# Three attention layers run as one pipeline of 48 groups

**Profile.** The page is one execution under the profiler, slowest core; times in us unless marked ns, Lnnn a source line. Parts: engine busy times, 40 slices in busy tenths (PEclk is TensorE's granted clock), DMA queues, the critical chain, the costliest instruction groups (busy, mean ns, idle before and its releaser), DMA issues. The chain is left out here.

```text
span 3160.1 us, 67582 instructions
## 1 busy us (share of the span) xinstructions
PE 3006.0 (95%) x25333; PEld 2710.6 (86%) x25333; DVE 2105.0 (67%) x3785; ACT 1376.1 (44%) x2220; POOL 579.7 (18%) x418
## 2 busy tenths in 40 slices
PE   6999999997999999976999999789999999999998
PEld 5999999996899999976999999668888888888886
DVE  5677767765588888876888888564444554566544
ACT  3454444443456656644566666342222232222221
POOL 1112221220111111110221112022222221111111
PEclk7999999998999999987999999889999999999999
DMA  5443444433444444425555555321221131111111
GB/s 166 113 110 103 106 107 110 107 93 105 128 127 125 126 126 130 126 76 148 131 129 139 136 130 129 114 99 65 74 73 53 54 126 61 54 41 52 41 41 40
DMA packets 198921, 317.05 MB, mean 100 GB/s; under 512 B 42113, under 2 KB 99585, under 8 KB 198305
## 3 DMA queue, kind: packets, MB, share of 16 engines
q1 hardware_dynamic: 198816, 315.64, 36.1%
HBM read 122.53 MB, written 41.94 MB: 52 GB/s over the span
## 5 line engine op out<-in xcount | busy, mean ns | idle before, releaser
L1572 DVE TENSOR_TENSOR mlp_act_t<-mlp_bank_u,mlp_sg 128x512 f32<-128x512 f32 x128 | 88.4, 690 | 452.9 <-ACT mlp_sg L1474 449.2
L953 DVE TENSOR_REDUCE L_top<-L_bank_s 128x4 f32<-128x512 f32 x384 | 263.6, 686 | 162.6 <-PE L_bank_s L616 158.8
L1474 ACT ACTIVATE mlp_sg<-mlp_bank_g 128x512 f32<-128x512 f32 x128 | 76.6, 598 | 628.8 <-PE mlp_bank_u L1387 628.7
L794 ACT ACTIVATE L_pth<-L_bank_t 128x512 f16<-128x512 f32 x384 | 227.7, 593 | 247.2 <-PE L_bank_t L625 247.0
L1614 POOL TENSOR_TENSOR mlp_al<-mlp_act_t,mlp_ah 128x512 fp32r<-128x512 f32 x128 | 174.8, 1365 | 856.3 <-ACT mlp_ah L1480 856.3
L799 ACT ACTIVATE L_shifted<-L_shifted,keep_lift 128x512 f32<-128x512 f32 x384 | 276.2, 719 | 122.9 <-DVE L_shifted L957 121.1
L961 DVE TENSOR_TENSOR L_ptl<-L_bank_t,L_pth 128x512 f16<-128x512 f32 x384 | 261.8, 682 | 49.0 <-ACT L_pth L794 48.9
L957 DVE TENSOR_TENSOR L_shifted<-L_bank_s,L_top 128x512 f32<-128x512 f32 x384 | 265.4, 691 | 18.3 <-DVE L_top L953 3.3
L1173 POOL TENSOR_TENSOR L_vr<-L_vf,keep_v 128x512 f32<-128x512 f32 x96 | 108.9, 1135 | 888.4 <-ACT keep_v L829 888.4
L574 PE MATMUL L_bank_a<-L_xh,L_wkh 128*128 128x256 f32 x768 | 232.1, 302 | 38.2 <-DVE L_wkl L102 24.9
L625 PE MATMUL L_bank_t<-keep_pack,L_shifted 128*128 128x128 f32 x1536 | 251.2, 287 | 13.0 <-ACT L_shifted L799 12.7
(11 more groups left out here) (266 smaller groups left out, 8741.1 us busy)
## 6 DMA issues: line engine op xcount, KB each, us to landing
L_ks<-L_kh SPq DMA_DIRECT2D x768, 64.0 KB, 2.0
L_qs<-L_qh SPq DMA_DIRECT2D x768, 64.0 KB, 2.0
L_ks<-L_kl SPq DMA_DIRECT2D x384, 64.0 KB, 2.0
L_qs<-L_ql SPq DMA_DIRECT2D x384, 64.0 KB, 2.0
resid<-L_xres SPq DMA_DIRECT2D x48, 512.0 KB, 2.9
L_xf<-resid SPq DMA_DIRECT2D x32, 512.0 KB, 3.8
L_xres<-resid SPq DMA_DIRECT2D x32, 512.0 KB, 4.1
mlp_xf<-resid SPq DMA_DIRECT2D x32, 512.0 KB, 4.6
```

The source lines that it names most:

```text
L794: nc.scalar.activation(pth[:, u % 2], bank_t[u % 2][:].rearrange("p (h j) -> p h j", h=4), ACT.Copy).then_inc(p_high, 1)
L953: nc.vector.reduce_max(top[:, u % 2, :], src, AX_X).then_inc(top_ready, 1)
```

**Old kernel.**

| what | value |
|---|---|
| median time | 3162.01 us |
| profiled execution | 3162.08 us, span 3160.1 us |
| granted TensorE clock, mean of the span | 0.968 |
| TensorE busy | 3006.0 us (95%) |
| weight load | 2710.6 us (86%) |
| VectorE busy | 2105.0 us (67%) |
| ScalarE busy | 1376.1 us (44%) |
| GpSimd busy | 579.7 us (18%) |

**Task.**

```python
x = x + _L0_cond_ref(x, cond_256, ...)           # attention, 16 heads of 32, times a coherence gate, plus a field term
x = x + _L1_cond_ref(x, mask_SxS_bk1, ...)       # masked attention, then RMS norm of its output, gain and shift
x = x + _L2_cond_ref(x, cond_256, ...)           # RMS norm, attention, residual, RMS norm, gated MLP
x = x + _L3_cond_ref(x, cond_256, ...)           # a filter and a rotation of four quarters
...
out = x @ Wq.T, x @ Wk.T, x @ Wv.T               # in each attention: projections,
attn = softmax(q @ k.T * scale)                  # per head,
out = (attn @ v) @ Wo.T
```

**Modification.** The three attention phases become one phase of 48 groups, numbered through, so that the pipeline of slots runs on over the layer's end: in the last group of a layer TensorE projects group 0 of the next one with the next layer's weights. All layers use one set of weight tiles. Each half of the next layer's weights is loaded (from ScalarE's queue) into a stage of its own and split over the old weights, in the slots named in the three tables, from the second last group of a layer to the first of the next; as before, the high part is ScalarE's and the low part VectorE's. The second layer's output norm and the third layer's input norm stand in the same groups three times (numbers 30, 31 and 32); there the third layer's norm goes to later slots. The preparation ahead of the first layer and the MLP stay as they are.

```diff
     def load(self, sp, n):
-        src = self.loads[n][0]
-        if positive(n + 1 - self.stages):
-            sp.wait_ge(self.low_done, n + 1 - self.stages)
-        sp.dma_start(self.stage[n % self.stages][:, 0:src.shape[1]], src).then_inc(self.loaded[n % self.stages], 16)
+        if self.before[n]:
+            sp.wait_ge(self.low_done, self.before[n][-1] + 1)
+        sp.dma_start(self.tile(n), self.loads[n][0]).then_inc(self.loaded[self.stage_of[n]], 16)
...
+        with ExitStack() as first_layer:
+            wh["c"], wl["c"] = (first_layer.enter_context(nc.sbuf_tensor(f"att_wc{part}", [P, CH, E], F32R)) for part in "hl")
...
+        FIRST, NEXT = 6, 8
+        kinds = [(0, n) for n in "cvo"] + [(layer, n) for layer in (1, 2) for n in "kqvo"]
+        loads = [(a[f"L{layer}_{n}"][:, m * CH // 2 * E:(m + 1) * CH // 2 * E], flat3(wh[n][:, part]), flat3(wl[n][:, part]))
+                 for layer, n in kinds for m, part in enumerate(halves)]
+        stage = [of[:].rearrange("p b e -> p (b e)"), shifted[:].rearrange("p n h j -> p (n h j)"), xres[:].rearrange("p c t -> p (c t)"),
+                 vr[:].rearrange("p b e -> p (b e)"), spare[:], tf[:].rearrange("p m c t -> p (m c t)")]
+        VR, SPARE, TF = 3, 4, 5
+        ws = Splitter(nc, hold, "att", loads, stage,
+                      [0, 1, 2, 3, 0, 1] + [SPARE, VR] + [SPARE, TF] * 6 + [TF, TF])
+        def load_at(layer, kind, m):
+            return FIRST + NEXT * (layer - 1) + 2 * "kqvo".index(kind) + m
+        LOAD_AT = {-2: {0: [("k", 0)], 2: [("k", 1)], 9: [("q", 0)], 12: [("q", 1)]}, -1: {1: [("v", 0)], 2: [("v", 1)], 7: [("o", 0)]}, 0: {4: [("o", 1)]}}
+        HIGH_AT = {-2: {7: [("k", 0)], 8: [("k", 1)], 11: [("q", 0)]}, -1: {0: [("q", 1)], 4: [("v", 0)], 5: [("v", 1)]}, 0: {3: [("o", 0)], 7: [("o", 1)]}}
+        LOW_AT = {-2: {7: [("k", 0)], 8: [("k", 1)], 11: [("q", 0)]}, -1: {1: [("q", 1)], 4: [("v", 0)], 5: [("v", 1)]}, 0: {3: [("o", 0)], 7: [("o", 1)]}}
...
+        def post(i):
+            return has(i, 0) and not (isinstance(i, int) and i < 1) and lay(i - 1) == 1
+        def pre(i):
+            return has(i, 2) and lay(i + 2) == 2
+        def fills_of(i):
+            return [("o", 0), ("o", 1), ("k", 0), ("q", 0), ("k", 1), ("q", 1)] + ([("c", 0), ("c", 1)] if lay(i + 1) == 0 else []) + [("v", 0), ("v", 1)]
+        def pieces_of(i):
+            fills = fills_of(i)
+            spans = [2, 2, 2, 2, 2, 1, 1, 1, 2, 2, 2, 1] if len(fills) == 10 else [2, 2, 2, 1, 1, 1, 1, 1, 2, 1, 1, 1]
+            pieces, at = [], 0
+            for n in spans:
+                pieces.append([(fills[m // 2], m % 2) for m in range(at, at + n)])
+                at += n
+            assert at == 2 * len(fills) and len(spans) == SLOTS
+            return pieces
...
+        def b_order(i):
+            if lay(i) == 0:
+                return ["coh", "vsum0", "ot0", "vsum1", "ot1"]
+            if post(i) and pre(i):
+                return ["post", "ot0", "pre", "ot1"]
+            return (["post"] if post(i) else []) + (["pre"] if pre(i) else []) + ["ot0", "ot1"]
...
         def iterate(eng, body):
-            body(0)
-            with eng.Fori(1, G - 2) as i:
-                body(i)
-            body(G - 2)
-            body(G - 1)
-        def has(i, ahead):
-            return not isinstance(i, int) or i + ahead < G
+            for layer in range(3):
+                lo = G * layer
+                body(lo)
+                cur[0] = layer
+                with eng.Fori(lo + 1, lo + G - 2) as i:
+                    body(i)
+                body(lo + G - 2)
+                body(lo + G - 1)
...
-                    if isinstance(p, int) and p == 0 and kind in order and kind != "o":
-                        pe.wait_ge(ws.low_done, 2 * order.index(kind) + 2)
+                    if isinstance(p, int) and p % G == 0 and m == 0:
+                        if p == 0 and kind in "cv":
+                            pe.wait_ge(ws.low_done, 2 * "cv".index(kind) + 2)
+                        if p > 0 and kind in "kqv":
+                            pe.wait_ge(ws.low_done, load_at(lay(p), kind, 1) + 1)
...
-                    pe.wait_ge(ws.low_done, len(ws.loads))
+                    pe.wait_ge(ws.low_done, FIRST)
+                if isinstance(i, int) and i in (G, 2 * G):
+                    pe.wait_ge(ws.low_done, load_at(lay(i), "o", 1) + 1)
...
+            def new_weights(i, s):
+                for n in swaps(i, s, HIGH_AT):
+                    layer, kind = kinds[n // 2]
+                    if n % 2 == 0:
+                        act.wait_ge(a_full[a_turn(0, (kind, 1))[0]], a_done(G * layer - 1, (kind, 1)))
+                    ws.high(act, n)
+                for n in swaps(i, s, LOAD_AT):
+                    if ws.stage_of[n] == VR:
+                        act.wait_ge(v_split, NB * (i + 1))
+                    if ws.stage_of[n] == TF and not [m for m in ws.before[n] if m >= FIRST]:
+                        act.wait_ge(t_split, 2 * G)
+                    ws.load(act, n)
...
-            if L1 or L2:
-                nc.vector.memset(eps[:], 1e-6).then_inc(eps_set, 1)
-            if L2:
-                add_squares(0)
-                ws.low(dve, 0)
-                norm_gains(0, k["g1"], k["b1"])
-                norm_start(0, 0)
-                norm_scale(0, xf)
-                for m in range(2):
-                    norm_end(0, xf, m)
...
+                    if s == 4 and post(i):
+                        norm_gains(0, i - 1)
+                        add_squares(norm_turn(0, i - 1))
+                    if s == 7 and post(i):
+                        norm_start(i, 0, i - 1)
+                    if s == (7 if post(i) else 4) and pre(i):
+                        norm_gains(1, i + 2)
+                        add_squares(norm_turn(1, i + 2))
+                    if s == (9 if post(i) else 7) and pre(i):
+                        norm_start(i, 1, i + 2)
+                    if s >= 10 and post(i) and not pre(i):
                         norm_add(i - 1, s - 10)
-                    if s >= 10 and L2 and has(i, 2):
-                        norm_end(i + 2, xf, s - 10)
-                    if s == 7 and L0 and has(i, 1):
+                    if s >= 10 and pre(i) and not post(i):
+                        norm_end(i + 2, s - 10)
+                    if s == 11 and pre(i) and post(i):
+                        norm_scale(1, i + 2)
+                        for m in range(2):
+                            norm_end(i + 2, m)
+                        for m in range(2):
+                            norm_add(i - 1, m)
+                    if s == 7 and has(i, 1) and lay(i + 1) == 0:
                         dve.wait_ge(a_free[0], a_done(i, ("c", 0)))
                         dve.wait_ge(a_free[1], a_done(i, ("c", 1)))
                         nc.vector.tensor_copy(tb[:], k["tanh_bias"][:, :, bass.ds(NB * (i + 1), NB)]).then_inc(tb_ready, 1)
...
-            with ExitStack() as wctx:
-                wh, wl = weight_tiles(wctx, "L0", "kqcvo")
-                k["wc2"] = wctx.enter_context(nc.sbuf_tensor("keep_wc2", [P, CH, 2 * H], F32R))
-                early = [(a["L0_" + n], flat3(wh[n]), flat3(wl[n])) for n in "kq"]
-                phase(prepare, a, early)
-                phase(attention, "L0", a["x"], scratch[0], wh, wl, {n: a["L0_" + n] for n in "cvo"})
-            for tag, src, dst in (("L1", scratch[0], scratch[1]), ("L2", scratch[1], scratch[2])):
-                with ExitStack() as wctx:
-                    wh, wl = weight_tiles(wctx, tag, "kvqo")
-                    phase(attention, tag, src, dst, wh, wl, {n: a[f"{tag}_{n}"] for n in "kqvo"})
+            wh, wl = weight_tiles(actx, "att", "kqvo")
+            k["wc2"] = shared("wc2", [P, CH, 2 * H], F32R)
+            early = [(a["L0_" + n], flat3(wh[n]), flat3(wl[n])) for n in "kq"]
+            phase(prepare, a, early)
+            phase(attention, [a["x"], scratch[0], scratch[1]], scratch[0:3], wh, wl, a)
         phase(gated_mlp, scratch[2], scratch[1], scratch[3], out, a["gate_w"], a["hid_w"], a["out_w"])
```

More of the change, by code:

```diff
@@ L343, in _, with attention @@
                 ws.low(dve, n)
[L346 to L353 removed]
+def attention(nc, hold, k, x_in, x_out, wh, wl, a):
+    ALL = 3 * G
     with ExitStack() as ctx:
         def sb(name, shape, dt=F32):
[L356 removed]
+            return ctx.enter_context(nc.sbuf_tensor(f"att_{name}", shape, dt))
         def sem(name):
[L359 removed]
+            return held(nc, hold, f"att_{name}")
         def bank(name):
[L362 to L364 removed]
+            return ctx.enter_context(nc.psum_tensor(f"att_{name}", [P, 512], F32))
         xf = sb("xf", [P, CH, T])
@@ L387, in attention @@
[L387 to L394, removed]
-        if L1 or L2:
[L396 to L401, removed]
+        tf = sb("tf", [P, 2, 2, T])
@@ new lines, in attention @@
+        th, tl = sb("th", [P, CH, T], F32R), sb("tl", [P, CH, T], F32R)
+        tb = sb("tb", [P, CH, NB])
```

(156 more changed lines are left out.)

286 lines of the change are left out of this document (114 added, 172 removed).

**Estimate beforehand.** TensorE was taken to set the pace in steady stretches and to lose time at layer boundaries. From 3162 us, 90 gained and 20 given back made 3092 us, range 3072 to 3114.

**Effect.** The edit saved 2.2% of the run time.

The changed kernel takes 3091.55 us (3090.77 to 3093.12) against 3162.03 us: 0.9775 of the time before, 95% interval 0.9759 to 0.9792, or 70.5 us less. The profiled execution took 3093.12 us, span 3091.3 us.

What follows compares the result with a forecast made beforehand.

Steps and rivals of the forecast that it cites:

- TensorE sets the pace, and the boundaries between layers leave it idle: Attention layers: TensorE busy 400.00 of 400 us in steady stretches, but idle 21.7 and 45.7 us around the two boundaries.
- The gross gain, about 90 us: Both layer boundaries: idle TensorE time of 21.7 and 45.7 us, plus 23 us for the low clock, is won back.
- The clock: Around both boundaries: mean clocks of 0.72 and 0.76 cost at most 29 us more, estimated at 23 us.
- What comes back at the first boundary, 3 us: First boundary: eight low parts of 1.22 us, 9.8 us in all, fit in VectorE's slack; 3 us allowed.
- What comes back at the second boundary, 17 us: Three groups with both layers' norms: about 10 us more VectorE work each, TensorE losing 5 to 6 us in each.
- The way to the other side, three groups at half clock: Groups with two norms: VectorE stalls halve TensorE's clock through three 37 us groups, 111 us lost, about 3183 us; slower 0.03.

**Why the prediction was right.**

The prediction gave 3092 us, the kernel takes 3091.55 us. The mechanism held. But two terms of the sum, what is gained and what comes back, were each some 8 to 12 us too small, and they cancelled: that the time came out within 1 us is luck.

In what follows a group is two batches, and 16 groups make a layer: 0 to 15 the first, 16 to 31 the second, 32 to 47 the third. A group lasts from VectorE's first reduction over its scores to that of the next group. The first boundary is where the first layer ends, the second where the second ends.

**TensorE sets the pace, and the boundaries between layers leave it idle: right.** Steady groups of the second and third layer take 37.1 and 35.3 us before and after the change. The gain lies in the groups around the two boundaries: groups 14 to 16 went from 162.3 to 126.1 us, groups 30 to 34 from 243.6 to 211.6 us. That is the main cause of the 70.5 us: TensorE goes on working where a layer ended and a new phase began. In these groups it does the same matmuls, its idle time fell from 75.3 to 24.4 us, and its busy time by 17.3 us as the mean clock rose (0.86 to 0.99 and 0.88 to 0.96). With the next layer's projections put behind the last group's own work, in one phase and with all else kept, the kernel took 3124.55 us, so 33 us of the gain are these projections filling the last group. Hiding the weights' conversion is a small part: the kernel before took 4.5 us less with nearly all of it left out. The rest, some 30 us, fits what the trace shows in the 15.1 us for which TensorE stood at the first boundary (4.9 us for the end of the phase, 3.8 for the load of x, 2.3 for splitting x, 4.0 for the weights), the like at the second boundary, where the third layer's first norm comes on top, and the low clock after it. No run took these apart.

**The gross gain, about 90 us: too small, because the window at the first boundary ended too early.** With the low parts of the new weights cut to one column, and with the third layer's norm left out of the three groups that carry the second layer's as well, the kernel took 3063.78 us, 98.3 us less than the kernel before. The boundary groups took 120.6 and 185.5 us, which is 41.7 and 58.1 us less than before, 99.8 in all. The prediction added TensorE's idle time in a window around each boundary and a correction for the clock. At the second boundary that is 45.7 us and at most 17.8 us, and 58.1 lies between. At the first it is 21.7 us and at most 10.7 us, which misses some 9 us even at its upper bound. Its window ended at 800 us, but the first scores of group 16 came only at 814.7 us. The window view of the kernel before for what was left out, and TensorE's longest wait in it (us, times, longest):

```profile
800.00:851.80 51.80, 44.33 (x418) 40.82 (x418) 25.52 (x47) 20.62 (x35) 7.84 (x6) 0.90 0.45 107
...
PE L_bank_s L612 <- DMA L_qs<-L_qh: 6.5, 2, 4.5
```

TensorE was idle for another 7.5 us, most of it waiting for the DMA that lays out the queries of the new layer's first group, and the clock was 0.90. With this stretch the same sum gives 29.2 us of idle time and at most 15.2 us for the clock, and 41.7 lies between. By terms over both boundaries, between the kernel before and this cut one TensorE's idle time fell by 69.6 us, where the prediction added 67.4, and its busy time by 30.1 us, where it gave the clock 23.

**The clock: right in kind.** The granted clock was 0.72 and 0.76 in the windows around the two boundaries and 0.97 and 0.96 in the same windows after. In the kernel before, TensorE stood for 15.1 us, and the matmuls of 256 columns behind that wait started 0.21 us apart, those ahead of it 0.12 us apart: the two levels of 1.2 and 2.4 GHz. The Trainium skill ("TensorE: Matmul & The Clock Gate", section "What's actually happening") says that an idle array falls to the half rate and a busy one returns to the full one; the trace agrees.

**What comes back at the first boundary, 3 us: too small.** With the low parts cut to one column, groups 14 to 16 (the last two of the first layer and the first of the second) took 5.4 us less. The prediction leaned on VectorE's average of five sixths or less busy. But group 15, with three low parts of 1.22 us, fell from 43.3 to 39.6 us, as much as the three lasted: the first of them stands where VectorE is busy for 9.76 of 10 us (740 to 750 us). The five low parts in the groups to either side gave 1.7 us together. An average share says nothing of the stretch in which the work is put.

**What comes back at the second boundary, 17 us: too small, and priced by the wrong thing.** It is 211.6 - 185.5 = 26.1 us. The prediction summed VectorE's durations, 6.5 us a group for the third layer's norm in the three groups that carry two. Cutting that arithmetic by about 4 us a group gave 5.7 us over the three groups. Leaving the norm out on all engines gave 211.6 - 188.7 = 22.9 us, 7.6 us a group. The difference is made by what the prediction did not price: ScalarE's squares (1.05 us) and square root (0.47 us) with a table load of 1.28 us to either side, TensorE's sum with its wait for the shared bank (2.8 us over three groups), and the second layer's addition, which stands in the last slot in these groups. These went away together and were not told apart. The Trainium skill ("ScalarE: Activation LUTs", section "What ACT_TABLE_LOAD costs") measured about 1283 ns for a table load, and adds a drain of about 1380 ns for a switch of tables. The trace agrees on the load, but shows no such drain: a load that began at 1318.92 us followed its forerunner by 0.03 us, and the square root behind it began at 1320.21 us.

**The way to the other side, three groups at half clock: did not come.** The prediction gave this way 111 us in the three groups with two norms, and 3183 us in all. TensorE waited in many short pieces, none over 3.9 us, and the clock of the three groups was 1.00, 0.93 and 0.96:

```profile
1296.00:1342.00 46.00, 42.82 (x450) 40.08 (x449) 39.69 (x75) 30.45 (x44) 8.86 (x7) 1.00 0.62 166
1343.00:1390.00 47.00, 41.18 (x410) 38.18 (x410) 38.47 (x74) 29.13 (x42) 10.15 (x7) 0.93 0.49 134
1390.00:1434.00 44.00, 38.37 (x404) 35.77 (x404) 36.05 (x66) 27.73 (x42) 8.80 (x7) 0.96 0.46 128
```

The way was not without ground: behind the longest of these waits, 3.87 us, matmuls of 256 columns started 0.21 us apart, from 1345.6 to 1350.6 us.

So the sum was 90 - 20 and the chip's was 99.8 - 31.5 (5.4 and 26.1) by the groups, 98.3 - 27.8 by the median times, all near 70.

**What to carry to other kernels.**

Size what a boundary between stages costs from the interval between two like events on either side, less the steady interval: it counts idle time and low clock at once (80.9 us here, where a steady group of that layer takes 44.3). A window that ends before the next like event leaves some out: here 7.5 us of idle time. Before work is moved into a pipeline, look at the very slots that get it, not at an engine's average: three subtractions of 1.22 us cost 3.7 us on an engine that was two thirds busy over the span. And a wait named after the last releaser is not worth its length: 15.1 us put down to a weight's low part shrank by 4.3 us when that work went.

**What the runs showed of the hardware.**

Eight VectorE instructions on one column of 128 partitions took 1.55 us, 0.19 us each, against 2.97 us on 128 columns: cutting the columns 128-fold saved half of the time. Operations that both kernels run lasted as long after the change as before it: gain and bias of the norm 441 ns against 440, a low part 1222 ns against 1225.
